# Odd units' loads on a GpSimd queue, and a warm-up of TensorE on a zero tile

## The edit

Units with an odd number are loaded by GpSimd on a queue of its own, with the same wait for a free buffer as before; even units, the pieces of `x` and all else stay with SyncE. GpSimd issues the loads of unit 1 before it makes the identity. The warm-up is now 8 matmuls of a zero tile, written by VectorE, in place of 15 transposes of the identity; the wait for the identity stands behind them.

```diff
--- before.py
+++ after.py
@@ -27,7 +27,7 @@
 RAW = 6
 SPLIT = 3
 XQ = T * C
-WARM = 15
+WARM = 8
 HALF = W // 2
 X_PARTS = 4
 EPS = 1e-5
@@ -57,6 +57,7 @@
         sums = sb("sums", [P, 2, W])
         rows = sb("rows", [P, 2, T, C])
         ident = sb("ident", [P, P])
+        dark = sb("dark", [P, P])
         coef = sb("coef", [P, N // P])
         t_col = sb("t_col", [P, 1])
         neg_t = sb("neg_t", [P, 1])
@@ -69,6 +70,7 @@
         ps_acc = pb("ps_acc", [P, WIDE + 1, W])
         ps_turn = pb("ps_turn", [P, T, C])
 
+        dark_ready = sem("dark_ready")
         identity_zeroed = sem("identity_zeroed")
         identity_ready = sem("identity_ready")
         evals_loaded = sem("evals_loaded")
@@ -170,6 +172,10 @@
 
             return [b for b in range(2 * BLOCKS) if turned_after(b) + lag == u]
 
+        def load_piece(eng, u, h):
+
+            eng.dma_start(raw[:, u % RAW, cols(u, h)], source(u, h)).then_inc(raw_loaded[u % RAW][h], 16)
+
         block = ctx.enter_context(nc.Block())
 
         @block.sync
@@ -202,7 +208,8 @@
                 if u >= RAW:
                     sp.wait_ge(lo_ready, made(u - RAW))
                 for h in range(pieces(u)):
-                    sp.dma_start(raw[:, u % RAW, cols(u, h)], source(u, h)).then_inc(raw_loaded[u % RAW][h], 16)
+                    if u % 2 == 0:
+                        load_piece(sp, u, h)
                 for n in x_due(1) if u == 0 else x_due(u + 2):
                     load_x(n)
                 if u >= PHASE - T and u < PHASE - T + X_PARTS:
@@ -280,10 +287,16 @@
 
         @block.gpsimd
         def _(pool):
-            nc.gpsimd.memset(ident[:], 0.0).then_inc(identity_zeroed, 1)
-            pool.wait_ge(identity_zeroed, 1)
-            nc.gpsimd.affine_select(out=ident[:], in_=ident[:], compare_op=ALU.not_equal, fill=1.0, base=0,
-                                    pattern=[[-1, P]], channel_multiplier=1).then_inc(identity_ready, 1)
+            for u in range(1, UNITS, 2):
+                if u >= RAW:
+                    pool.wait_ge(lo_ready, made(u - RAW))
+                for h in range(pieces(u)):
+                    load_piece(pool, u, h)
+                if u == 1:
+                    nc.gpsimd.memset(ident[:], 0.0).then_inc(identity_zeroed, 1)
+                    pool.wait_ge(identity_zeroed, 1)
+                    nc.gpsimd.affine_select(out=ident[:], in_=ident[:], compare_op=ALU.not_equal, fill=1.0, base=0,
+                                            pattern=[[-1, P]], channel_multiplier=1).then_inc(identity_ready, 1)
 
         @block.vector
         def _(dve):
@@ -396,6 +409,7 @@
                         r = norm(g, src(m), m)
                     r.then_inc(normed, 1)
 
+            nc.vector.memset(dark[:], 0.0).then_inc(dark_ready, 1)
             nc.vector.memset(eps_col[:], EPS).then_inc(eps_ready, 1)
             low_x(0)
             for u in range(UNITS):
@@ -495,9 +509,10 @@
                     lo_products(u, h - 1)
                 lo_products(u, steps(u) - 1)
 
+            pe.wait_ge(dark_ready, 1)
+            for _ in range(WARM):
+                nc.tensor.matmul(ps_turn[:, 0], dark[:], dark[:], start=True, stop=True)
             pe.wait_ge(identity_ready, 1)
-            for _ in range(WARM):
-                nc.tensor.transpose(ps_turn[:, 0], ident[:], ident[:])
             for u in range(UNITS):
                 unit(u)
                 for b in due(u, 0):
```

## What the kernel has to compute

```python
x_spec = jnp.einsum('nk,nc->kc', adj, x)
coefs = jnp.exp(-evals * t_eff)[:, None]
out = jnp.einsum('nk,kc->nc', adj, coefs * x_spec)
result = layernorm(x + out, axis=-1)
```

## Baseline

| what | before |
|---|---|
| time, three runs | 373.51, 374.12 and 744.98 us |
| profiled execution, time | 373.36 us |
| profiled execution, span | 371.6 us |
| TensorE matmul, busy | 362.8 us (98%) |
| VectorE, busy | 331.2 us (89%) |
| ScalarE, busy | 270.1 us (73%) |
| GpSimd, busy | 0.7 us |
| DMA packets on the queue of SyncE | 94.4% of 16 engines' span |
| HBM read | 138.43 MB |
| median from issue to landing, 1 MB loads of the first units | 12.1 us |
| the same, loads of the second product | 8.6 us |

### One profiled run, no edit

The page is one execution under the profiler, slowest core; times in us unless marked ns, Lnnn a source line. Parts: engine busy times, 40 slices in busy tenths (PEclk is TensorE's granted clock), DMA queues, the critical chain, the costliest instruction groups (busy, mean ns, idle before and its releaser), DMA issues.

```text
span 371.6 us, 4351 instructions
## 1 busy us (share of the span) xinstructions
PE 362.8 (98%) x1615; PEld 297.6 (80%) x1615; DVE 331.2 (89%) x316; ACT 270.1 (73%) x220; POOL 0.7 (0%) x6
## 2 busy tenths in 40 slices
PE   8899999999999999999999999999999999999993
PEld 6678788878888888888888888888888888888882
DVE  3888889899789987999989998999999899998973
ACT  4887778787687768889977777767767667677640
POOL 0000000000000000000000000000000000000000
PEclk9999999999999999999999999999999999999998
DMA  7999999999999999999999999999999999999700
GB/s 253 414 411 409 422 421 410 424 421 422 420 422 421 422 419 422 413 377 424 421 420 400 421 362 390 411 360 423 342 405 404 374 422 304 428 391 390 317 2 28
DMA packets 23637, 140.82 MB, mean 379 GB/s; under 512 B 2880, under 2 KB 3392, under 8 KB 8768
## 3 DMA queue, kind: packets, MB, share of 16 engines
q1 hardware_dynamic: 23616, 140.54, 94.4%
HBM read 138.43 MB, written 2.10 MB: 378 GB/s over the span
## 4 chain that ended last, share of the span: by engine, by line
PE 87%; DMA 7%; SPq 2%; DVE 2%; ACT 1%; issue 1%; DVEq 0%
PE ps_acc L458 28%; PE ps_acc L469 28%; PE ps_acc L461 28%; DMA raw<-in_a_wide 7%; PE ps_turn L437 2%; SPq L205 2%; DVE a_lo L300 1%; ACT a_hi L233 1%; SPq L178 0%; DVE rows L368 0%; DVE stat L337 0%; DVE x_lo L292 0%; PE ps_turn L446 0%; DVE sums L332 0%; DVE mean_var L345 0%
## 5 line engine op out<-in xcount | busy, mean ns | idle before, releaser
L300 DVE TENSOR_TENSOR a_lo<-raw,a_hi 128x2048 fp32r<-128x2048 f32 (+2 forms) x162 | 293.7, 1839 | 29.4 <-ACT a_hi L233 27.4
L233 ACT ACTIVATE a_hi<-raw 128x2048 fp32r<-128x2048 f32 (+2 forms) x162 | 250.2, 1559 | 72.2 <-PE ps_acc L461 42.2
L458 PE MATMUL ps_acc<-a_hi,x_hi 128*128 128x512 f32 x256 | 101.8, 398 | 1.6 <-ACT a_hi L233 1.5
L458 PE MATMUL ps_acc<-a_hi,y_hi 128*128 128x512 f32 x256 | 100.4, 392 | 0.0
L461 PE MATMUL ps_acc<-a_hi,x_lo 128*128 128x512 f32 x256 | 100.2, 392 | 0.0
L461 PE MATMUL ps_acc<-a_hi,y_lo 128*128 128x512 f32 x256 | 99.7, 389 | 0.0
L469 PE MATMUL ps_acc<-a_lo,x_hi 128*128 128x512 f32 x256 | 69.4, 391 | 0.0
L469 PE MATMUL ps_acc<-a_lo,y_hi 128*128 128x512 f32 x256 | 68.5, 389 | 0.0
L458 PEld LDWEIGHTS ps_acc<-a_hi,x_hi 128*128 128x128 f32 x256 | 48.4, 189 | 14.0 <-issue 2.6
L469 PEld LDWEIGHTS ps_acc<-a_lo,x_hi 128*128 128x128 f32 x256 | 48.0, 188 | 10.8 <-DVE a_lo L300 0.9
L461 PEld LDWEIGHTS ps_acc<-a_hi,x_lo 128*128 128x128 f32 x256 | 48.5, 190 | 9.7
(11 more groups left out here) (25 smaller groups left out, 34.3 us busy)
## 6 DMA issues: line engine op xcount, KB each, us to landing
raw<-in_a_rows SPq DMA_DIRECT2D x64, 1024.0 KB, 8.6
raw<-in_a_wide SPq DMA_DIRECT2D x36, 1024.0 KB, 12.1
raw<-in_a_cols SPq DMA_DIRECT2D x16, 1024.0 KB, 10.0
raw<-in_a_wide SPq DMA_DIRECT2D x22, 512.0 KB, 12.5
x_raw<-in_x_turned SPq DMA_DIRECT2D x4, 512.0 KB, 9.5
out<-rows SPq DMA_DIRECT2D x7, 256.0 KB, 8.2
raw<-in_a_wide SPq DMA_DIRECT2D x4, 256.0 KB, 3.4
x_raw<-in_x SPq DMA_DIRECT2D x2, 512.0 KB, 12.7
```

The lines of the kernel that those rows point to most:

```text
L233: nc.scalar.activation(a_hi[:, u % SPLIT, span(u, h)], raw[:, u % RAW, span(u, h)], ACT.Copy)\
L300: nc.vector.tensor_tensor(a_lo[:, u % SPLIT, span(u, h)], raw[:, u % RAW, span(u, h)], a_hi[:, u % SPLIT, span(u, h)].bitcast(F32), ALU.su ...
L458: nc.tensor.matmul(acc, side_hi[:, tile], part, start=k == 0, stop=False)
```

## Expected

Loads were taken to bound the kernel until about 41 us, then TensorE matmuls to the end. Terms of -0.2 (warm-up), -0.8 (start) and +1.5 us (order) made about +0.5 us: 374.6 us predicted, range 371.8 to 379.5 us.

## Measured

The edit cost 0.9% of the run time.

The changed kernel takes 377.24 us (376.63 to 377.89, four runs) against 374.27 us before. The ratio is 1.009, with a 95% interval of 1.0078 to 1.0102: about 3 us slower. One of the four runs of before, of 744.98 us, is left out of that ratio; the other three have a median of 374.12 us.

A forecast was written before the change was run, and what follows sets the result against it.

The forecast's parts named there:

- the side that it named: Whole kernel: slightly slower, by about +0.5 us, at 374.6 us; 86% chance of staying within 2%.
- its sum: Whole kernel: -0.2 us (warm-up), -0.8 us (earlier start of unit 1), +1.5 us (order of landing), about +0.5 us.
- The warm-up gains nearly nothing: Kernel start: warm-up begins up to 0.7 us earlier, but the first real matmul still waits for data; 0 to 0.3 us gained.
- The second queue adds no bandwidth where the engines are full: Loads until about 41 us: the 16 DMA engines are already full at 412 GB/s, so a second queue brings no more.
- It starts unit 1 about 2.5 us earlier: 0 to 1.5 us gained: Kernel start: unit 1's load starts earlier, while the engines are not yet full; counted as -0.8 us.
- An even unit may land 1 to 3 us later than in strict order: Loads sharing the engines: even and odd units land nearly together and TensorE waits for the even one; counted as +1.5 us.
- The two terms: Earlier start of unit 1, -0.8 us, and later landing of even units, +1.5 us, added together in the sum.
- After 41 us the slack of 5% and six buffers hide the order: Late kernel: TensorE is never idle and asks 389 GB/s, about 5% below what the engines gave, so landing order costs nothing.
- The strongest way to a larger loss: GpSimd descriptors or disturbing streams lower the DMA rate; at 360 GB/s about 388 us; 11% for over 2% slower.

## Review

### Why the prediction came out as it did

The main cause, first: with two queues that both have work, the DMA engines take packets from each in turn, so loads no longer land in the order in which they are needed, while the total rate is unchanged (413 GB/s against 412 from 20 to 40 us). With the split of the loads alone and the old warm-up the kernel took 377.03 us against 373.73 us; with the new warm-up alone 374.03 us. In the changed kernel itself the loss arises at the start: unit 0, the second piece of x and with them unit 1 come late on TensorE (unit 1 at 14.07 us in place of 10.50 us), TensorE then runs unit 1 at half its clock, and after that it works without a break to the end. That the order costs time by itself was shown with GpSimd loading only the odd units from 13 on: unit 12, issued at the same time as before, landed after 18.68 us in place of 13.79 us, and the kernel took 378.60 us.

The measured 377.24 us lies within the range of the forecast (371.8 to 379.5 us) and on the side that it named, but the loss is 3.0 us where its sum had 0.5 us. The range was wide enough for it; the sum was not right, and two of its terms missed. Point by point:

- "The warm-up gains nearly nothing", 0 to 0.3 us: right, ratio 1.000 (0.9989 to 1.0011) for the warm-up alone. The first real matmul came 0.4 us earlier and had to wait for data at once.
- "The second queue adds no bandwidth where the engines are full": right, with 413 GB/s against 412 GB/s from 20 to 40 us. Before that, from 3 to 9 us, the engines moved 377 GB/s where they had moved 352 GB/s; that is 0.15 MB more, in the wrong order.
- "It starts unit 1 about 2.5 us earlier: 0 to 1.5 us gained", taken as -0.8 us: this term was wrong in its sign. Unit 1 did land earlier (its second half at 8.19 us in place of 10.54 us), but its 4 KB packets took two thirds of the engines from the 2 KB packets of unit 0 (68 packets of one queue against 67 of the other between 8 and 9 us, with 0.28 and 0.13 MB). The last piece of unit 0 was rounded at 10.67 us in place of 7.55 us, the second piece of x at 12.46 us in place of 8.08 us, and unit 1 could not start before 14.07 us (10.50 us before). In place of a gain there was a delay of 3.57 us. The step that failed is that unit 1 would start earlier by landing earlier: the sum left out that the first unit needed by TensorE would be held up for it, and the size of the packets was not in the sum at all.
- "An even unit may land 1 to 3 us later than in strict order", with TensorE waiting for it, taken as +1.5 us: half right. Unit 12 was rounded 2.79 us later (43.44 us against 40.65 us), within the 1 to 3 us. But TensorE, late from the start, reached unit 12 only at 46.41 us and did not wait for it.
- The two terms don't add up, either: they are bounds of which the later counts. With unit 1 loaded in four pieces unit 1 started 1.9 us sooner than in the changed kernel and TensorE was 2.4 us late at unit 11 in place of 5.2 us, but it then waited for unit 12, and the kernel took 377.76 us.
- Not foreseen: after the gaps between the late pieces the granted clock was 0.50 (1.2 GHz) from 9 to 19 us, where it had been 1.00, and unit 1 took 5.13 us. How much of the time that is stays open. At most about 1.8 us is an estimate from the trace: unit 12, rounded at 43.44 us, could not start before about 44.6 us at any clock, and started at 46.41 us. Of four executions of the changed kernel three had a mean granted clock of 0.983 or 0.984 and took 376.91 to 377.89 us, and the one of 0.996 took 376.63 us, 0.3 to 1.3 us less. With zero matmuls put into the gaps unit 1 ran at full clock but started at 16.79 us, and the kernel took 377.17 us.
- "After 41 us the slack of 5% and six buffers hide the order": right. The delay of TensorE was 4.4 us from unit 13 on and 4.1 us at the end of the span.
- The strongest way to a larger loss that was named, a rate below 389 GB/s with loads issued by GpSimd, did not happen: 390 GB/s late in the kernel. With all loads in order on GpSimd's queue the kernel took 375.43 us against 374.05 us, and its trace shows that as a shift at the start.

### What to carry to other kernels

A second queue doesn't make full DMA engines faster; it gives up the order of landing. Where loads are consumed in one order and the engines are the limit, as in the first 41 us here, keep them on one queue. To put what is needed first on the queue with the larger packets might also do; it was not tried, and neither was a second queue issued by an engine other than GpSimd. When two bounds lie within 1 or 2 us of each other, the start of the pipeline and a unit some way down it, relief of one alone can show nothing in the time. The Trainium skill, in "DMA: Bandwidth & Descriptors", section "Issuing engines are not separate DMA queues", says that issuing from several engines saves only the issuers' time. This case agrees: SyncE was relieved of every other load (0.43 us each in the first 12 us, 0.33 us for a 1 MB load later), the rate of the engines stayed the same from 20 us on, and the kernel became slower.

### What the runs showed of the hardware

- Two queues that both have work get equal numbers of packets, not equal bytes: 68 and 67 packets with 0.28 and 0.13 MB in 1 us with 4 KB and 2 KB packets, 77 and 77 packets with 0.63 and 0.20 MB in 2 us where GpSimd's had 8 KB, and 145 and 145 packets, 211 GB/s each, with 8 KB on both.
- Loads issued by GpSimd are recorded with 4 KB packets even where a partition's row is 2 KB, and an issue takes it 0.53 us, where SyncE took 0.43 us for the loads of the first 12 us and 0.33 us for a 1 MB load later.
- Kernels with two queues varied more than those with one: 376.85 to 380.05 us with unit 1 in four pieces and 376.55 to 378.56 us with the split alone (four runs each), against 373.21 to 374.31 us in 13 runs of the kernel before. Why was not looked into.
- The clock: in the changed kernel TensorE was idle for 1.46 us before 7.12 us and for 1.30 us before 9.38 us, and from there its matmuls came 0.43 us apart, at 1.2 GHz, until 19 us, when the clock rose to 2.4 GHz again. With the new warm-up alone it was idle for 1.12 us before 8.56 us and for 1.56 us before 11.35 us, and the granted clock was 0.50 from 14 to 16 us. With unit 1 in four pieces no idle time was over 1.20 us up to 16 us, and the clock stayed at 1.00.
